# A GNN layer on one core: a circle of 8 pairs of gathered rows in place of 35, and gathers that are handed over without a wait for earlier ones

### Which function is being tuned?

```
h    = relu(layernorm(x))                            # 3125 x 128
hW   = einsum('nd,tdf->tnf', h, W_edge) + b_edge     # one linear map for each edge type
msg  = hW[etype, src]                                # 50000 x 128
msg  = msg / counts[dst, etype]                      # mean over the edges of one type into one node
agg  = segment_sum(msg, dst)
hN   = einsum('nd,tdf->tnf', h, W_node) + b_node     # one linear map for each node type
out  = x + relu(hN[ntype] + agg)
```

### What does the change do?

The circle has `SLOTS` = 8 pairs, the last eight of the 35 pairs that `G` still holds, and 16 semaphores `landed` in place of 8, one for each slot's tile. The waits for the gather three earlier go. From the ninth pair on, POOL waits until PE has finished the pair eight earlier, and then hands over the pair's gathers one behind the other. The wait for `mask_ready` moves into the other path, as no gather writes to the low slots of `G` any more.

```
-    NEAR = 3
...
-    TURN = 8
+    SLOTS = 8
+    TURN = 2 * SLOTS
...
         def slot_of(pair):
-            return (pair + BODY) % (BODY + LATE)
+            return BODY + LATE - SLOTS + pair % SLOTS
...
                 for a in range(2):
-                    gather(pool, 2 * (BODY + j) + a, src_t[:, 2 * j + a:2 * j + a + 1],
+                    gather(pool, 2 * slot_of(j) + a, src_t[:, 2 * j + a:2 * j + a + 1],
                            landed[2 * j + a])
             pool.wait_ge(flag_ready, 1)
             bad = pool.value_load(flag[0:1, 0:1], min_val=0, max_val=FLAG_MAX)
-            pool.wait_ge(mask_ready, 1)
             with pool.If(bad < 1):
-                for n in range(2 * LATE - NEAR):
-                    wait_landed(pool, n)
                 for pair in range(LATE, PAIRS):
-                    if pair >= LATE + BODY:
-
-                        pool.wait_ge(pair_mm, pair - LATE + 1)
+                    if pair >= SLOTS:
+
+                        pool.wait_ge(pair_mm, BODY + pair - SLOTS + 1)
+                        pool.sem_inc(issuing, 1)
                     for a in range(2):
                         if not is_fetched(pair, a):
                             n = gathers_upto(pair, a)
-                            wait_landed(pool, n - NEAR)
-                            pool.sem_inc(issuing, 1)
                             gather(pool, 2 * slot_of(pair) + a, src_t[:, 2 * pair + a:2 * pair + a + 1], landed[n % TURN])
             with pool.Else():
+                pool.wait_ge(mask_ready, 1)
```

### Where does the old version spend its time?

One profiled execution on the slowest core, in us unless ns is written; L12 is line 12 of the kernel. 1 busy time (PEld: TensorE's weight loads), 2 busy tenths in 40 slices (PEclk: granted clock), 3 DMA queues, 4 the chain that ended last, 5 costly groups with the idle time before them and its releaser, 6 DMA issues.

```text
span 621.5 us, 9756 instructions
## 1 busy us (share of the span) xinstructions
PE 434.3 (70%) x3143; PEld 351.9 (57%) x3143; DVE 363.0 (58%) x913; ACT 172.7 (28%) x402; POOL 405.8 (65%) x384
## 2 busy tenths in 40 slices
PE   0269849977786675776776776767766776776687
PEld 0169628865565563665564565555645564565477
DVE  5966778876635545645645545646545646545633
ACT  2922424423313303213203213213203203303300
POOL 8067775666765576766766765766766766776760
PEclk9755559997977977978987978988898978988979
DMA  5541154333323313223323223223223323323320
GB/s 149 147 108 51 38 165 163 120 117 111 111 64 112 114 51 104 74 91 119 91 80 109 78 89 114 81 90 111 87 83 112 90 81 112 104 64 116 112 55 13
DMA packets 32497, 60.35 MB, mean 97 GB/s; under 512 B 7416, under 2 KB 22836, under 8 KB 29236
## 3 DMA queue, kind: packets, MB, share of 16 engines
q1 hardware_dynamic: 19372, 34.83, 17.1%
q0 software_dynamic: 11776, 24.14, 14.2%
q10 hardware_dynamic: 1296, 0.71, 0.5%
HBM read 56.01 MB, written 3.65 MB: 96 GB/s over the span
## 4 chain that ended last, share of the span: by engine, by line
DMA 57%; issue 17%; PE 16%; POOL 6%; DVE 2%; ACT 1%; SPq 1%; POOLq 0%; DVEq 0%; ACTq 0%
DMA G<-h_table,src_t 56%; POOL G L390 6%; PE out_ps L337 6%; PE acc L693 5%; PE misc L276 2%; PE out_ps L328 1%; DMA xs<-in_x_dram 1%; ACT union_a L543 1%; SPq L402 1%; PE misc L337 1%; PE node_ps L317 0%; POOLq L505 0%; PE out_ps L330 0%; DVE bsel L907 0%; PE misc L328 0%
## 5 line engine op out<-in xcount | busy, mean ns | idle before, releaser
L390 POOL DMA_INDIRECT G<-h_table,src_t x368 | 392.2, 1066 | 198.3 <-DMA G<-h_table,src_t 113.6
L693 PE MATMUL acc<-oh,G 128*128 128x384 f16 (+1 forms) x784 | 148.7, 322 | 150.6 <-issue 83.5
L973 DVE TENSOR_TENSOR S<-S,acc 128x384 f32 x196 | 108.2, 552 | 207.5 <-PE acc L693 207.0
L693 PEld LDWEIGHTS acc<-oh,G 128*128 128x128 f16 x784 | 75.3, 105 | 214.1 <-issue 124.2
L337 PE MATMUL out_ps<-w_all,union_a 128*128 128x128 f32 x768 | 120.7, 324 | 0.0
L337 PEld LDWEIGHTS out_ps<-w_all,union_a 128*128 128x128 f32 x768 | 116.7, 240 | 0.8
L964 DVE TENSOR_SCALAR oh<-iota,seg 128x224 f16<-128x224 f16 (+1 forms) x396 | 102.7, 313 | 10.3 <-issue 10.3
L283 ACT ACTIVATE G<-misc 128x256 f16<-128x256 f32 x24 | 9.2, 384 | 317.4 <-PE misc L276 306.7
L276 PE MATMUL misc<-hh,union_c 128*128 128x256 f16 x600 | 79.5, 278 | 0.0
L276 PEld LDWEIGHTS misc<-hh,union_c 128*128 128x128 f16 x600 | 59.7, 100 | 6.2
L296 ACT ACTIVATE dg<-id,wmask 128x128 f16<-128x128 f16 x200 | 60.7, 386 | 0.0
(11 more groups left out here) (97 smaller groups left out, 171.1 us busy)
## 6 DMA issues: line engine op xcount, KB each, us to landing
union_b<-rc_table SPq DMA_DIRECT2D x25, 1024.0 KB, 4.8
G<-h_table,src_t POOLq DMA_INDIRECT x368, 2.6
h_table<-hh SPq DMA_DIRECT2D x5, 320.0 KB, 2.6
src_row<-in_src_dram SPq DMA_DIRECT2D x24, 64.0 KB, 2.9
out_dram<-os SPq DMA_DIRECT2D x24, 64.0 KB
xs<-in_x_dram SPq DMA_DIRECT2D x4, 320.0 KB, 5.1
w_all<-in_L_gnn_W_node_dram SPq DMA_DIRECT2D x1, 512.0 KB
xs<-in_x_dram SPq DMA_DIRECT2D x1, 256.0 KB
```

What stands on the lines that cost most here:

```text
L390: nc.gpsimd.indirect_dma_start(out=G[:, slot, :], out_offset=None, in_=h_table[:, :], in_offset=bass.IndirectOffsetOnAxis(ap=index, axis=0 ...
L693: last = nc.tensor.matmul(window[:, :, 0:w], G[:, 2 * g_slot + a, part * D:(part + 1) * D], oh[:, o, a, 0:R * w].rearrange("p (t n) -> p t ...
L973: nc.vector.tensor_tensor(span, span, acc[bank][:, 0:R * W].rearrange("p (t n) -> p t n", n=W), ALU.add).then_inc(s_add, 1)
```

### What were the times without the change?

| what | value |
|---|---|
| median of 3 runs | 623.2 us (619.66 to 623.7) |
| the profiled execution | 623.44 us |
| its span, first to last instruction | 621.5 us |
| mean granted TensorE clock in it | 0.857 |
| PE busy | 434.3 us (70%) |
| VectorE (DVE) busy | 363.0 us (58%) |
| ScalarE (ACT) busy | 172.7 us (28%) |
| GpSimd (POOL) busy | 405.8 us (65%) |
| HBM | 96 GB/s over the span |

### Faster or slower?

Change in run time: -7.0%.

The changed kernel takes 578.46 us (median of 4 runs, 576.66 to 582.22) against 623.11 us: a ratio of 0.9305, with a 95% interval from 0.9259 to 0.9351. The forecast was 575.0 us within 560 to 610, and faster. The profiled execution took 577.35 us; its span is 575.5 us, with a mean granted TensorE clock of 0.881. Some executions of a kernel take over 1.5% longer than its fastest one, and the ratios given here leave them out.

The account below looks back on a forecast made before the run. POOL, handing over gathers, was taken to set the pace. 341 gathers after 88.6 us take 464.4 us, to 552.7; plus 16.5 of tail, 4.5 for VectorE meetings and 1.9 around the span: 575 us, range 560 to 610.

Parts of the forecast that it names:

- point 1: POOL's waits for landed gathers go; its idle time beyond 0.30 us per gather, 66.7 us, is the gain.
- the full circle: The part of POOL's 66.7 us of standing not due to landed waits, with all 35 pairs taken: 6.3 us.
- point 2: Circle shrinks from 35 pairs to 8; POOL stands until about 70.4 us, 27 gathers out at 88.6 us, before 37.
- point 3: POOL's new wait for PE's pair eight earlier is free: worst use 8 us of some 20, margin 12 us.
- point 4: Two or three more gathers queue up behind the load where POOL's wait stopped it; cost taken as nothing.
- The second rival: Queue holds no more than three gathers, so waiting moves into the gather instruction: 639 us, slower; chance 0.09.
- point 5: POOL's gathers held by VectorE's instructions: 1.75 us per block today, 0.2 us per block added, 4.5 us in all.
- The upper bound of this point: Three compares per block each hold a gather 0.50 us and the scale 1.66: 3.3 us per block.
- that rival: PE or VectorE takes the pace; here all gathers' meetings with VectorE cost their most, 606 us; chance 0.17.
- PE followed: PE, needing 17.1 us of work per block, keeps up with POOL's pace of 20.6 us per block.
- a sign: What would show the forecast right: PE's waits at the sums shrink to some 3 to 4 us per block.
- the tail: PE's own work from the last gather's end to the end of the span: 16.5 us, taken as unchanged.

Follow-up runs that it names:

- the run with five: The changed kernel, circle of 8 pairs, with a landed wait for the gather five earlier put in: 581.86 us (578.12 and 585.61).

### Why was the prediction right?

- **The landed waits (point 1) were the gain.** The prediction counted 66.7 us of standing. With the circle of 8 held fixed, taking the wait away is worth 60 us: 73 us of standing go, and 368 x 0.027 = 10 come back, as a gather costs 1.078 us on average in place of the 1.051 of the run with the wait. The prediction put 6.3 of the 66.7 down to the full circle; these are nine idle times with their 0.305 us each, so only 3.6 us are standing. That these waits stood where nothing needed protecting is seen from the run without them.
- **The head start (point 2) came out close, in part by luck.** 27 gathers were to be out at 88.6 us; in the trace the 27th ends at 88.9. POOL stands until 71.2 us, not 70.4, but the gather that VectorE's two long instructions hold takes 4.79 us, not 5.36, and the two nearly cancel. The cost of the short circle was 15.5 us in one pair of runs (22 pairs against 8) and 18 in the other (35 against 8, with the wait).
- **The wait for PE (point 3) was free.** POOL did not stop for it after the head. The 8 us of use per slot were about right, since four pairs almost suffice.
- **More gathers in flight (point 4) cost nothing.** Up to five are out behind the scale, and each is written in 0.94 us. The second rival (the queue holds three) is shown false by this and by the run with five. The Trainium skill (DMA: Bandwidth & Descriptors, section Anatomy of one DMA — SWDGE (gpsimd) path) says of the writing of descriptors that many can be emitted before the incremental cost shows. That speaks of what writing costs and gives no depth of a queue. With up to five gathers out none cost more than its 0.94 us for that, and no run here shows where it ends.
- **Meetings with VectorE (point 5) were sized well for this kernel.** 1.070 us per gather against 1.057 before is 0.013 x 15 = 0.2 us per block, the value that I had taken, and the reason holds: from 100 us on 42 gathers lost 10.6 us at compares, where 31 had lost 7.6 before, and 22 lost 29.6 us at scales against 28.4. The upper bound of this point was added up wrongly: 3 x 0.50 + 1.66 are 3.2 us per block, not 3.3, which makes that rival about 603 us in place of 606. The rule of the Trainium skill (SBUF — State Buffer, section SBUF: two separate sides) is borne out by the split scale: the gather goes on at the end of one of VectorE's instructions. That it does so some 0.1 us behind that end, as the Trainium skill has it, cannot be read here, since a gather still writes for most of a microsecond afterwards (0.82 us behind the scale shown above).
- **PE followed, as far as the pace goes.** 20.6 us per block were forecast and 20.6 measured. PE's waits are 102.9 / 22.8 = 4.5 us per block, a little over the 3 to 4 that were given as a sign, since its own work takes 366.3 / 22.8 = 16.1 us of a block and not 17.1. The one term that was too small is the tail: I took 16.5 us from the last gather's end to the end of the span, and it was 575.5 - 557.3 = 18.2 us. The prediction said that PE falls back by a pair or two and cost that at nothing; at the end of the program there is no later gather to hide it, and it is paid once. PE begins the sums of the last but one pair 1.8 us behind the end of the last gather, in place of 0.1. These 1.7 us are most of the 2.4 us by which the profiled execution (577.35) lay above the forecast of 575.
- **One statement on the cause was too simple.** I put POOL's standing down to the load of reciprocals alone. With the load cut to an eighth, 30 of 67 us remained, and in the kernel before only 49 of the 67 stood at the load. The sum did not need the cause, since the change takes the whole wait away, so this did not show in the time. The load's transfers were also placed half a microsecond late: in the earlier trace rows the full slices run from 286.0 to 289.5 us.

### What carries over to other kernels?

A wait that protects no data should be asked what it costs at the moment when transfers are slowest, not on average: here, with 8 pairs, one more gather in flight bought 44 of the 60 us and two more bought 57, and a circle of four pairs without the wait stopped POOL for only 7 us behind the head. Where an engine works without a stop, its own row (busy time plus a fixed gap per instruction equals the stretch) is better proof of the bound than the chain that ended last, which may walk along another engine that is merely fed in time. And where POOL writes a queue's descriptors without a stop, a long VectorE instruction that holds it can be cheaper in pieces: at 2.3 us it was here, at 0.7 us it was not.

### What did the runs show that I had not expected?

- The share of an engine in the chain is no measure of the bound: PE at 63% of it, and 28 us of its work in 350 us taken out while POOL handed over as many gathers.
- Splitting one VectorE instruction of 2.29 us into four, which takes VectorE 0.25 us longer, made the kernel 27 us faster (562.9 to 536.3), most of it as 23 scales each gave POOL back about 1.1 us.
- Cutting the next longest instructions, of 0.7 us, in the same way gave nothing (536.3 to 536.9).
